# Layer norm with the deviation folded into rotation tables, V and the router, on eight cores

### What does this kernel compute?

```python
def _layernorm(x, axis=-1, eps=1e-5):
    m = jnp.mean(x, axis=axis, keepdims=True)
    v = jnp.var(x, axis=axis, keepdims=True)
    return (x - m) / jnp.sqrt(v + eps)

xn = _layernorm(x, axis=-1)
# attention: q, k, v projections of xn, rotation of q and k, causal softmax, output projection
q = q * cos + rotate_half(q) * sin
k = k * cos + rotate_half(k) * sin
scores = jnp.einsum('bhqd,bhkd->bhqk', q, k) / math.sqrt(D)
out = jnp.einsum('bhqk,bhkd->bqhd', softmax(scores), v)
s = jnp.einsum('bso,ho->bsh', out, Wo)
# router: top 2 of 4 experts, softmax gates, rank-16 adapters
logits = flat @ Wr.T
mid = jnp.einsum('tf,erf->ter', flat, A)
delta = jnp.sum(gates[:, :, None] * einsum(mid, B) * SCALE, axis=1)
x = x + s * silu(delta)
```

### What was edited?

Let r be the reciprocal deviation of a token. Before, xn becomes r x - r mean, by a multiplication and an addition over the whole chunk. After, only the mean is subtracted. The factor r is applied later: the cosine and sine tables of the chunk's columns are multiplied by r (all rotations of Q and K read them), each V head is multiplied by r as it is copied from its transpose (r is brought to tokens on partitions by a small TensorE transpose), and the router's logits and gates are multiplied by it. K, V and router projections run on the centred x.

The loads, squares and sums are done in eighths of a chunk (four blocks) instead of quarters, with four buffers of squares instead of two. TensorE's first stage begins with the sums of chunk 0 alone and weaves those of chunk c + 1 between the projections of chunk c; the K projection waits for each eighth of the subtraction instead of for the whole chunk. The logits, V transposes and gates of a chunk come one chunk later. TensorE no longer waits in pe_start for const_sb, which is loaded behind chunk 0, but at the first V transpose. V's transposes are written into the bank of V's own projection (pv0 and pv1 lie on pp0 and pp1) instead of p_pt, so the next projection but one waits for V's copy.

```diff
...
-            sq = [sb(p0, f"sq{i}", [128, 4096], BF16) for i in range(2)]
+            sq = [sb(p0, f"sq{i}", [128, 2048], BF16) for i in range(4)]
+            tri = sb(p0, "tri", [128, 16], F32)
+            mbf = [sb(p0, f"mbf{i}", [128, TC], BF16) for i in range(2)]
             mean = sb(p0, "mean", [128, TC], F32)
             var = sb(p0, "var", [128, TC], F32)
-            lnv = sb(p0, "lnv", [128, TC], F32)
-            rstd = [sb(p0, f"rstd{i}", [128, TC], BF16) for i in range(2)]
-            nmr = [sb(p0, f"nmr{i}", [128, TC], BF16) for i in range(2)]
+            rstd = [sb(p0, f"rstd{i}", [128, TC], F32) for i in range(2)]
...
+    p_v = psums(("pv0", [128, 1024], BF16), ("pv1", [128, 1024], BF16))
...
-    def pe_sums(t, c):
-        if c >= 2:
-            t.wait_ge(s_mv, 3 * (c - 1))
-        for q in range(4):
-            n = 4 * c + q
+    vt_at = {4 * p + 3 + 2: p for p in range(START - 1, NPU) if OBS[PU[p][0]][0] == "V"}
+    logits_at, gates_at = 4 * START, 4 * START + 3
+
+
+    def pe_sums(t, c, eighths):
+        for q in eighths:
+            n = 8 * c + q
+            if c >= 2 and q == 0:
+                t.wait_ge(s_mv, 4 * (c - 1))
             t.wait_ge(s_sq, n + 1)
-            for k in range(8):
-                hb = 8 * q + k
+            for k in range(4):
+                hb = 4 * q + k
                 t.matmul(p_sx[c % 2][:], ones, xn[c][:, hb * TC:(hb + 1) * TC], start=(hb == 0), stop=(hb == NHB - 1))
-                mm = t.matmul(p_sy[c % 2][:], ones, sq[n % 2][:, k * TC:(k + 1) * TC],
+                mm = t.matmul(p_sy[c % 2][:], ones, sq[n % 4][:, k * TC:(k + 1) * TC],
                               start=(hb == 0), stop=(hb == NHB - 1))
             mm.then_inc(s_sum, 1)
...
             if p >= 2:
-                t.wait_ge(s_pev, p - 1)
+                if OBS[PU[p - 2][0]][0] == "V":
+                    t.wait_ge(s_vev, VT_CNT[p - 2])
+                else:
+                    t.wait_ge(s_pev, p - 1)
+        if p < START and o == 0:
+            t.wait_ge(s_xn, 8 * c + 2 * k + x + 1)
...
     def pe_transpose_v(t, p):
+        if p == 1:
+            t.wait_ge(d_const, 16)
         t.wait_ge(s_pev, p + 1)
-        wait_transpose_bank(t, ("V", p))
         for b in range(4):
-            mm = t.transpose(p_pt[:, b * 128:(b + 1) * 128], qraw[p % 2][:, b * 128:(b + 1) * 128], ident)
+            mm = t.transpose(p_v[p % 2][:, b * 128:(b + 1) * 128], qraw[p % 2][:, b * 128:(b + 1) * 128], ident)
         mm.then_inc(s_vt, 1)
...
     def pe_logits(t, c):
+
+        t.wait_ge(s_rstd, c + 1)
+        if c >= 1:
+            t.wait_ge(s_g4, c)
+        for b in range(4):
+            mm = t.transpose(p_g[:, 16 + b:17 + b], rstd[c % 2][0:1, b * 128:(b + 1) * 128], eye4[0:1, 0:1])
+        mm.then_inc(s_rct, 1)
...
     def pe_start(t):
-        t.wait_ge(d_const, 16)
         t.wait_ge(d_const0, 16)
         t.wait_ge(d_cf, 16)
-        pe_sums(t, 0)
-        pe_sums(t, 1)
+        pe_sums(t, 0, range(8))
         for c in range(NC):
-            for k in range(4):
+            if c + 1 < NC:
+                pe_sums(t, c + 1, (0, 1))
+            if c >= 1:
+                pe_logits(t, c - 1)
+                pe_transpose_v(t, 2 * c - 1)
+            for k in (0, 1):
                 pe_eighth(t, 2 * c, k, 0)
                 pe_eighth(t, 2 * c, k, 1)
-            pe_router(t, c)
-            pe_logits(t, c)
+            if c + 1 < NC:
+                pe_sums(t, c + 1, (2, 3))
+            for k in (2, 3):
+                pe_eighth(t, 2 * c, k, 0)
+                pe_eighth(t, 2 * c, k, 1)
+            if c + 1 < NC:
+                pe_sums(t, c + 1, (4, 5))
             for k in range(4):
                 pe_eighth(t, 2 * c + 1, k, 0)
                 pe_eighth(t, 2 * c + 1, k, 1)
-            pe_gates(t, c)
-            if c + 2 < NC:
-                pe_sums(t, c + 2)
-            t.wait_ge(s_g4, c + 1)
-            pe_transpose_v(t, 2 * c + 1)
+            if c >= 1:
+                pe_gates(t, c - 1)
+            if c + 1 < NC:
+                pe_sums(t, c + 1, (6, 7))
+            pe_router(t, c)
...
         t.wait_ge(s_scale, s + 1)
-        wait_transpose_bank(t, ("T", s))
+        if s == 0:
+            t.wait_ge(s_g4, NC)
+        elif on_scalar(s - 1):
+            t.wait_ge(s_teva, TEVA_CNT[s - 1])
+        else:
+            t.wait_ge(s_tevd, TEVD_CNT[s - 1])
...
-        act_squares(a, 0, range(4))
-        act_rstd(a, 0)
-        act_squares(a, 1, range(4))
-        act_rstd(a, 1)
+        act_squares(a, 0, range(8))
         for c in range(NC):
-            if c + 2 < NC:
-                act_squares(a, c + 2, (0, 1))
+            if c >= 1:
+                act_logits(a, c - 1)
+            if c + 1 < NC:
+                act_squares(a, c + 1, range(6))
+            act_rstd(a, c)
+            if c >= 1:
+                act_gate_exp(a, c - 1)
             act_evict_projection(a, 2 * c)
-            act_logits(a, c)
-            act_gate_exp(a, c)
+            if c + 1 < NC:
+                act_squares(a, c + 1, (6, 7))
             act_evict_projection(a, 2 * c + 1)
-            act_gates(a, c)
-            if c + 2 < NC:
-                act_squares(a, c + 2, (2, 3))
-                act_rstd(a, c + 2)
+            if c >= 1:
+                act_gates(a, c - 1)
+        act_logits(a, NC - 1)
+        act_gate_exp(a, NC - 1)
+        act_gates(a, NC - 1)
...
-    def dve_mean_var(v, c):
-        v.wait_ge(s_sum, 4 * (c + 1))
+    def dve_mean(v, c):
+        v.wait_ge(s_sum, 8 * (c + 1))
+        v.tensor_scalar(mbf[c % 2][:], p_sx[c % 2][:], INV_H, None, ALU.mult).then_inc(s_mv, 1)
+
+    def dve_center(v, c, eighths):
+        m_bc = bass.AP(mbf[c % 2], 0, [[TC, 128], [0, 4], [1, TC]])
+        for q in eighths:
+            x4 = bass.AP(xn[c], 4 * q * TC, [[NHB * TC, 128], [TC, 4], [1, TC]])
+            if q == 0:
+                v.wait_ge(s_mv, 4 * c + 1)
+            v.tensor_tensor(x4, x4, m_bc, ALU.subtract).then_inc(s_xn, 1)
+
+    def dve_var(v, c):
         if c >= 1:
-            v.wait_ge(s_ln, c)
+            v.wait_ge(s_rstd, c)
         v.tensor_scalar(mean[:], p_sx[c % 2][:], INV_H, None, ALU.mult).then_inc(s_mv, 1)
-        v.wait_ge(s_mv, 3 * c + 1)
+        v.wait_ge(s_mv, 4 * c + 2)
         v.tensor_tensor(var[:], mean[:], mean[:], ALU.mult).then_inc(s_mv, 1)
-        v.wait_ge(s_mv, 3 * c + 2)
+        v.wait_ge(s_mv, 4 * c + 3)
         v.scalar_tensor_tensor(var[:], p_sy[c % 2][:], INV_H, var[:], ALU.mult, ALU.subtract).then_inc(s_mv, 1)
 
-    def dve_normalise(v, c):
+    def dve_trig(v, c):
+
         v.wait_ge(s_rstd, c + 1)
-        v.scalar_tensor_tensor(nmr[c % 2][:], mean[:], -1.0, rstd[c % 2][:], ALU.mult, ALU.mult).then_inc(s_nmr, 1)
-        r_bc = bass.AP(rstd[c % 2], 0, [[TC, 128], [0, 4], [1, TC]])
-        n_bc = bass.AP(nmr[c % 2], 0, [[TC, 128], [0, 4], [1, TC]])
-        for q in range(8):
-            x4 = bass.AP(xn[c], 4 * q * TC, [[NHB * TC, 128], [TC, 4], [1, TC]])
-            v.tensor_tensor(x4, x4, r_bc, ALU.mult).then_inc(s_xm, 1)
-            if q == 0:
-                v.wait_ge(s_nmr, c + 1)
-            v.wait_ge(s_xm, 8 * c + q + 1)
-            v.tensor_tensor(x4, x4, n_bc, ALU.add).then_inc(s_xn, 1)
+        for x in (0, S):
+            tc = trig[:, x + c * TC:x + (c + 1) * TC]
+            v.tensor_tensor(tc, tc, rstd[c % 2][:], ALU.mult).then_inc(s_trig, 1)
+
+    def dve_rstd_tokens(v, c):
+        v.wait_ge(s_rct, c + 1)
+        v.wait_ge(s_lgp, c + 1)
+        v.tensor_copy(rstdc[:, 4 * c:4 * c + 4], p_g[:, 16:20]).then_inc(s_rc, 1)
...
-        v.tensor_copy(vt[g % 2][:, 4 * c:4 * c + 4, :], p_pt[:, 0:TC]).then_inc(s_vev, 1)
-
-    def dve_router(v, c):
-
-        n = 12 * c
+        if p < START:
+            v.wait_ge(s_rc, c + 1)
+        v.tensor_tensor(vt[g % 2][:, 4 * c:4 * c + 4, :], bass.AP(p_v[p % 2], 0, [[1024, 128], [128, 4], [1, 128]]),
+                        bass.AP(rstdc, 4 * c, [[16, 128], [1, 4], [0, 128]]), ALU.mult).then_inc(s_vev, 1)
...
     def dve_start(v):
-        v.wait_ge(d_cf, 16)
-        dve_mean_var(v, 0)
-        dve_normalise(v, 0)
-        dve_mean_var(v, 1)
-        dve_normalise(v, 1)
-        v.wait_ge(d_trig, 16)
         for c in range(NC):
+            dve_mean(v, c)
+            dve_center(v, c, (0, 1))
+            if c >= 1:
+                dve_rstd_tokens(v, c - 1)
+                dve_evict_v(v, 2 * c - 1)
+            dve_center(v, c, range(2, 8))
+            dve_var(v, c)
+            if c >= 1:
+                dve_router_rank(v, c - 1)
+            if c == 0:
+                v.wait_ge(d_trig, 16)
+            dve_trig(v, c)
+            if c >= 1:
+                dve_router_gates(v, c - 1)
             for part in range(4):
                 dve_rotate(v, 2 * c, part)
-            dve_router(v, c)
-            dve_mid(v, c)
-            if c + 2 < NC:
-                dve_mean_var(v, c + 2)
-            dve_evict_v(v, 2 * c + 1)
```

(108 more changed lines are left out.)

3 lines of the change are left out of this document (1 added, 2 removed).

### What did one profiled run look like?

The page is one execution under the profiler, slowest core; times in us unless marked ns, Lnnn a source line. Parts: engine busy times, 40 slices in busy tenths (PEclk is TensorE's granted clock), DMA queues, the critical chain, the costliest instruction groups (busy, mean ns, idle before and its releaser), DMA issues.

```text
span 3230.3 us, 62625 instructions; the slowest of 8 cores (3226.0 to 3230.3 us)
## 1 busy us (share of the span) xinstructions
PE 3102.8 (96%) x20896; PEld 1658.4 (51%) x20896; DVE 2026.4 (63%) x4528; ACT 1319.7 (41%) x2678; POOL 53.7 (2%) x105
## 2 busy tenths in 40 slices
PE   4789999999999999999999999988999999999999
PEld 1335555555555555555555555555544444444444
DVE  3648878888887887887887888788611111111111
ACT  4315555555555555555555555556500000000000
POOL 1000000000000000000000000000000000000000
PEclk9899999999999999999999999999999999999999
DMA  9611111111111111111111111115454344434441
GB/s 156 107 27 34 37 34 23 36 36 36 36 34 34 28 34 34 36 37 34 33 26 35 36 36 36 36 29 174 118 126 106 102 113 111 107 100 115 111 108 70
DMA packets 70295, 206.60 MB, mean 64 GB/s; under 512 B 7904, under 2 KB 24032, under 8 KB 57056
## 3 DMA queue, kind: packets, MB, share of 16 engines
q0 software_dynamic: 14544, 102.93, 19.2%
q1 hardware_dynamic: 55440, 99.66, 9.0%
HBM read 255.67 MB, written 49.81 MB: 95 GB/s over the span
## 4 chain that ended last, share of the span: by engine, by line
PE 86%; DVE 7%; issue 3%; ACT 2%; DMA 1%; another core or an unknown queue 0%; DVEq 0%; POOL 0%; ACTq 0%; SPq 0%; POOLq 0%
PE pp L325 36%; PE pp L446 27%; PE p_pt L402 7%; PE ps L393 6%; PE p_o L419 6%; DVE negm L786 2%; PE pp L433 1%; DMA const_sb<-consts 1%; DVE xn L636 1%; DVE xn L640 1%; PE sx L310 1%; PE sy L311 1%; ACT pr L563 1%; DVE pr L775 1%; DVE ps L784 0%
## 5 line engine op out<-in xcount | busy, mean ns | idle before, releaser
L325 PE MATMUL pp<-xn,wg 128*128 128x512 bf16 x6144 | 1559.1, 380 | 0.4 <-DVE xn L640 0.4
L786 DVE TENSOR_REDUCE negm<-ps 128x1 f32<-128x1024 f32 (+7 forms) x768 | 701.0, 913 | 91.2 <-PE ps L393 31.5
L325 PEld LDWEIGHTS pp<-xn,wg 128*128 128x128 bf16 x6144 | 540.6, 98 | 395.0 <-issue 5.5
L446 PE MATMUL pp<-xn,wg 128*128 128x512 bf16 x2816 | 631.2, 379 | 0.7 <-ACT xn L578 0.6
L563 ACT ACTIVATE pr<-ps,negm 128x1024 bf16<-128x1024 f32 (+7 forms) x512 | 478.6, 935 | 171.6 <-DVE negm L786 160.3
L808 DVE TENSOR_TENSOR outst<-pp,ost 128x512 f32<-128x512 f32 x128 | 88.5, 692 | 705.1 <-PE pp L446 705.1
L446 PEld LDWEIGHTS pp<-xn,wg 128*128 128x128 bf16 x2816 | 266.9, 98 | 321.8 <-issue 19.6
L402 PEld LDWEIGHTS p_pt<-const_sb,pr 128*128 128x128 bf16 x4352 | 300.0, 98 | 215.4 <-issue 62.2
L402 PE MATMUL p_pt<-const_sb,pr 128*128 128x128 bf16 x4352 | 368.1, 219 | 41.8 <-DVE vt L679 22.5
L597 ACT ACTIVATE ost<-pp 128x512 bf16<-128x512 f32 x120 | 71.7, 597 | 800.4 <-PE pp L433 800.4
L419 PEld LDWEIGHTS p_o<-ptt,vt 128*128 128x128 bf16 x4352 | 299.3, 98 | 141.9 <-issue 1.8
(11 more groups left out here) (77 smaller groups left out, 1474.3 us busy)
## 6 DMA issues: line engine op xcount, KB each, us to landing
wg<-Wblk POOLq DMA_DIRECT2D x48, 1024.0 KB, 9.7
xs<-xT SPq DMA_DIRECT2D x128, 256.0 KB, 4.1
outT<-outst SPq DMA_DIRECT2D x128, 256.0 KB, 3.4
wg<-Wo_blk POOLq DMA_DIRECT2D x22, 1024.0 KB, 11.3
xn<-xC POOLq DMA_DIRECT2D x16, 1024.0 KB, 68.0
OTs<-ost SPq DMA_DIRECT2D x124, 128.0 KB, 1.7
xn<-OTs SPq DMA_DIRECT2D x4, 3968.0 KB, 15.2
wgx<-Wo_blk POOLq DMA_DIRECT2D x10, 1024.0 KB, 11.2
```

The source lines that it names most:

```text
L325: mm = t.matmul(p_pr[p % 2][:], wg[o % 2][:, hb * 128:(hb + 1) * 128], xn[c][:, hb * TC:(hb + 1) * TC], start=(hb == 0), stop=(hb == NHB - 1))
L446: mm = t.matmul(p_pr[k % 2][:], wo[nb % 3][:, h * 128:(h + 1) * 128], xn[c][:, h * TC:(h + 1) * TC], start=(h == 0), stop=(h == NQH - 1))
L786: v.tensor_reduce(negm[:, k:k + 1], p_s[s % 2][:, 0:nb * 128], AX.X, ALU.max, negate=True).then_inc(s_max, 1)
```

### What were the times without the change?

| what | value |
|---|---|
| time, median of 3 runs | 3232.52 us |
| fastest, slowest run | 3232.12, 3401.47 us |
| the profiled execution's own time | 3231.84 us |
| its span (slowest core) | 3230.3 us |
| spans of the eight cores | 3226.0 to 3230.3 us |
| TensorE busy | 3102.8 us (96% of the span) |
| VectorE, ScalarE busy | 2026.4 us (63%), 1319.7 us (41%) |
| granted TensorE clock, mean of a core | 0.994 to 0.995 |
| bytes per time by DMA, first and second of 40 slices (80.8 us each) | 156 and 107 GB/s |
| busy share of DMA in these slices, in tenths | 9 and 6 |
| busy share of TensorE in the first four slices, in tenths | 4, 7, 8, 9 |

### What happened to the run time?

Change in run time: -1.7%.

The changed kernel takes 3177.82 us (median) against 3232.78 us: a ratio of 0.983, with a 95% interval of 0.9816 to 0.9845, 55 us less. In some executions part of the chip ran at a lower granted clock; the ratios leave the clearly disturbed ones out, but those of the last two experiments still mix executions without a disturbance (the kernel before at 3231 to 3232 us) with ones a little disturbed (3257 to 3259 us), so there the undisturbed times stand beside the ratio, and all positions in the traces are read on undisturbed cores.

What follows compares the result with a forecast made beforehand. The prediction took TensorE to bound the kernel, with waits in the first and main stages counting equally: 3232.5 - 34 (first stage) - 17 (main stage) = 3181.5 us, so 3182 us expected, range 3164 to 3203.

Steps and rivals of the forecast that it cites:

- the two terms of the sum: Gains of 34 us in the first stage and 17 us in the main stage, taken from 3232.5 us.
- 34 us forecast for the first stage: First stage: one VectorE pass less, earlier sums and filled waits start the main stage at 195 us instead of 228.7.
- 17 us for the main stage: Main stage: V's own bank removes 22.5 us of TensorE waits, some returning at VectorE's other evictions; 17 us net.
- the pass's price: First stage, normalisation: the change takes away one of VectorE's two passes, 39 us of VectorE.
- the new stage's path: First stage: chunk 0 summed at 37 us, loads followed until about 86 us, then TensorE the limit, though not wholly.
- the waiting of before: First stage before: beyond some 138 us of TensorE work, 34.2 us for const_sb, then normalisation, with half-clock stretches behind waits.
- to follow the loads: First stage: until about 86 us the order follows the loads, which fill the first slices at 156 GB/s.
- the last step: First stage, third router's end to the last's: 165 to 194 us, including some 3 us waiting for the gates before.
- 3 us a chunk: First stage, after each router: squares of the chunk after the next wait behind ScalarE's logits copy, costing some 3 us.
- gave part back: Main stage: V's copy still occupies VectorE, so some of 22.5 us returns at the other eviction's waits, 10.4 us before.
- the strongest way to the other side: Woven order chains three engines, first stage ends near 240 us; V's wider multiply returns 17 us: 3244 us; slower 0.03.

Runs made afterwards that it cites:

- the last two experiments: Fold in the old order with half the mean subtracted twice: 3201.78 and 3202.88 us; whole change with two squares ahead of the logits' copy: 3169.07 us.

### Why was the prediction right, and which terms were off?

The time forecast was 3182 us and the measured one is 3177.82 us, but the two terms of the sum were each off, and the errors cancel in part: 34 us forecast for the first stage against 28.9 measured, 17 us for the main stage against 25.3. The mechanism was the right one in both; that the sum lies 4 us from the time owes something to luck.

**The main cause.** The 55 us have two sources of about the same size, a PSUM bank of its own for V's transposes and one pass over x less on VectorE:

| kernel | main stage starts, traced core | median of the cores | time |
|---|---|---|---|
| before | 228.74 us | 227.5 us | 3232.5 us |
| V's own bank alone | 227.05 us | 226.6 us | 3206 us |
| bank and fold, old order | 205.55 us | 204.2 us | 3182 us |
| bank and new order, both passes | 219.09 us | 215.8 us | 3196 us |
| bank and fold, old order, the mean subtracted in two halves | 228.10 us | 225.6 us | 3202 us |
| the whole change | 199.82 us | 197.9 us | 3178 us |

The bank alone shortened the main stage from 2023.4 to 1996.4 us, 27 us. Of the first stage's gain the fold is the larger part: with the bank in place, the fold alone moved the start of the main stage by 21.5 us, the new order alone by 8.0 us (10.8 by the medians), and both together by 27.3 us. The fold acts by the length of VectorE's work and by nothing else that was found: with the mean subtracted in two halves, so that VectorE had two passes again while the subtraction waited for no deviation, the whole gain was gone. What the order is made of (the early start, the sums between projections, the projection that follows the subtraction by eighths) was not taken apart.

**How the second pass reached TensorE.** TensorE did not wait for the normalised x but once, for 0.4 us. The waits for the gates (the router's softmax weights), 15.8 us in two waits, were put down to the small operations of the router. The two fences are of VectorE and TensorE in the kernel before, chunk 1 (start, duration, instruction). The last addition of chunk 2 starts at 146.74 us, and only behind it come the rotation and the router of chunk 1, whose logits had been ready since about 139 us; TensorE, done with V at 145.8 us, waits 7.89 us for the gates:

```profile
128.16 1.22 DVE L636 TENSOR_TENSOR xn<-xn,rstd 128x2048 bf16<-128x2048 bf16 x1
...
146.74 1.23 DVE L640 TENSOR_TENSOR xn<-xn,nmr 128x2048 bf16<-128x2048 bf16 x1
147.99 0.42 DVE L652 TENSOR_TENSOR rot<-qraw,trig_sb 64x512 bf16<-64x512 bf16 x1
...
153.13 0.43 DVE L724 TENSOR_TENSOR gx<-dl,grec 128x256 bf16<-128x256 f32 x1 [0.17 <-DVE grec L717]
```

```profile
138.73 7.08 PE L325 MATMUL pp<-xn,wg 128*128 128x512 bf16 x32
...
153.70 0.60 PE L358 MATMUL p_g<-const,gx 128*64 128x128 bf16 x4 [7.89 <-DVE gx L724]
```

With the fold alone in the old order, the subtraction of the same chunk takes 9.16 us, the gates are formed at 140.78 us and V's projection ends at 143.4 us, so that there is no wait (VectorE of that kernel):

```profile
124.58 9.16 DVE L621 TENSOR_TENSOR xn<-xn,mbf 128x2048 bf16<-128x2048 bf16 x8
...
140.78 0.42 DVE L738 TENSOR_TENSOR gx<-dl,grec 128x256 bf16<-128x256 f32 x1 [0.17 <-DVE grec L731]
```

The prediction had the pass's price (39 us of VectorE) and the new stage's path right, but it spoke of the waiting of before as normalisation, where the queue behind the normalisation was what counted.

**The early start of the sums.** The longest wait of the page before, 34.2 us for const_sb, was worth nothing by itself: with that wait alone moved, the first sums began at 16.99 us and the kernel took the same time (ratio 1.0011, 0.9991 to 1.003). The sums of chunk 1 then wait for its loads, and the lead of 4 us at the first K projection is spent at the copy of the logits, which stands on ScalarE behind squares whose data has not landed. The prediction did not price it apart from the rest, and was right to follow the loads until chunk 1 was there. What the early start is worth inside the new order no run shows.

**The first stage, 34 us forecast and 28.9 measured.** The prediction placed the ends of the four chunks' routers at 86, 125, 165 and 194 us. On the traced core they ended at 89.4, 130.4, 171.4 and 198.7 us. So 3.4 us of the shortfall stand at the first router, 3.0 us behind the next two, and the last step gave 1.7 us back. The first is late because the router's weights, aw, landed 2.1 us after TensorE was ready for them, and the router then took 8.75 us instead of 7.07. That is of this core: on the other seven the first router took 7.07 us and ended at 86.0 to 87.8 us. The prediction had no term for it.

```profile
80.64 8.75 PE L324 MATMUL p_aw<-xn,aw 128*68 128x512 bf16 x32 [2.05 <-DMA aw<-aw_blk]
...
123.32 7.07 PE L324 MATMUL p_aw<-xn,aw 128*68 128x512 bf16 x32
...
164.32 7.07 PE L324 MATMUL p_aw<-xn,aw 128*68 128x512 bf16 x32
```

After it and after the second router, the squares of the next chunk stand on ScalarE behind the copy of the router's logits. The prediction named that wait and gave it 3 us a chunk; the waits are 2.62 and 2.68 us, but TensorE falls to half clock behind them, as the length of the matmuls shows (0.63 us each, then 0.38):

```profile
92.02 0.59 PE L287 MATMUL sx<-xn,const 128*128 128x512 bf16 x1 [2.62 <-ACT sq L491]
92.40 0.63 PE L288 MATMUL sy<-sq,const 128*128 128x512 bf16 x1
...
94.96 0.41 PE L288 MATMUL sy<-sq,const 128*128 128x512 bf16 x1
95.21 0.38 PE L287 MATMUL sx<-xn,const 128*128 128x512 bf16 x1
```

Sixteen matmuls take 5.0 us here, against 3.5 us at full clock. With two squares moved ahead of the copy both waits went, the step from router to router fell from 41.0 to 36.75 us, 4.25 us for each wait, and the kernel took 3169.07 us against 3177.82. So the step was right and its size was short by the half clock. The matmuls start 0.43 us apart at first and 0.215 us at the end; the granted clock is 0.50 from 92 to 95 us, the level of 1.2 GHz, and 1.00 from 95 to 97 us, that of 2.4 GHz.

**The main stage, 17 us forecast and 25.3 measured.** The prediction took the 22.5 us of waits for V's copy and gave part back, because the copy still occupies VectorE. Nothing substantial came back: the waits for VectorE's other evictions went from 10.4 to 11.6 us. And the waits are less than the whole cost. With the bank alone the main stage became 27.0 us shorter for 28 V transposes, 0.96 us each, where the listed wait is 0.80 us on the mean; where the other 0.16 us went is not shown. The changed kernel has 25.3 us of it; its main stage also holds the logits, the V transposes and the gates of chunk 3, which were in the first stage before.

V's copy did get longer, as the strongest way to the other side had it: 0.42 us before, 0.69 us after. According to the Trainium skill (VectorE: DVE Perf Modes, "What auto-detection actually checks"), the engine takes its packed mode for a two-source operation only if every tensor is 16-bit and has a step of 1 or -1. The trace agrees for the type: the multiplication of the tables by r has an fp32 factor with a step of 1 and takes 0.69 us, while the rotation's multiplication of the same size in bf16 alone takes 0.42 or 0.43 us. The factor of V's copy is fp32 too, but it is also one value repeated along a row (a step of 0), so which of the two slows it is not shown. The longer copy cost next to nothing: no instruction of TensorE is shown waiting for it, and the main stage is 1996.4 us with the short copy alone and 1997.0 us with the long one, in the kernel with the fold in the old order (205.55 to 2202.6 us).

The wait for V's copy could not simply be left out: in the kernel before, the attention's transposes write p_pt from its first column on, which the copy of V still reads. The Trainium skill (PSUM — Partial Sum Buffer, "PSUM bank collisions raise a hardware error") would ask for a wait even between different columns of one bank, since it has semaphores guard PSUM by bank and group of 32 partitions and not by address. No run here shows what an access without the wait would do.

**The other side.** A first stage ending near 240 us and a lost gain in the main stage did not come. The woven order does chain three engines, but with the whole change the stage keeps 0.96 of the granted clock up to 199.82 us, against 0.92 up to 228.74 us before. With both passes left in the woven order, the K projection was held 14 times, for 17.0 us in all, and the stage still ended 8.0 us earlier than with the bank alone.

### What carries over to other kernels?

A wait that is put down to a tiny operation is to be followed back along that operation's engine: here a router of a few microseconds stood behind 20 us of normalisation, and halving that work paid more than weaving the order around it. Before a long first wait is priced, ask what the next step waits for: 34 us for a constant were worth nothing when taken away alone. A buffer that two streams share, each rarely, can cost its wait at every crossing; moving one stream to a bank that was idle at that moment gave back 27 us here, where the profile listed 22.5 us of wait.

### What did the runs show of the hardware?

A wait of 2.6 us cost 4.25 us on the traced core: TensorE's matmuls of 512 columns start 0.43 us apart after it, for about seven of them, and 0.215 us apart from then on. After pauses of 0.5 us (the waits for the logits' copy at 172.26 and 199.51 us) they stay at 0.215.

But the length of a pause alone did not decide it. In the changed kernel's profiled execution every core waits 2.51 or 2.52 us before the last router; on five cores its 32 matmuls then took 7.07 us, which is full rate, and on three 8.64 to 8.75 us, a part of them at half rate. In the kernel with two squares moved the same pause was followed by 7.07 us on two cores and 8.61 to 8.75 us on six. The pause of 2.62 or 2.63 us after the first router, too, was followed by full rate on three cores, and one of 3.51 us on the traced core, before the sums at 62.91 us, by full rate as well. So the same pause in the same program can cost 1.5 to 1.7 us of half rate or nothing, and cores of one execution differ in it.
